# Early-fusion transformer, one core: row maxima of the short query tile in two runs of heads, and another order of loads and norms

**Profiler page.** The page is one execution under the profiler, slowest core; times in us unless marked ns, Lnnn a source line. Parts: engine busy times, 40 slices in busy tenths (PEclk is TensorE's granted clock), DMA queues, the critical chain, the costliest instruction groups (busy, mean ns, idle before and its releaser), DMA issues. The chain is left out here.

```text
span 2854.9 us, 73690 instructions
## 1 busy us (share of the span) xinstructions
PE 2516.8 (88%) x25454; PEld 1889.6 (66%) x25454; DVE 1854.3 (65%) x8085; ACT 1396.8 (49%) x3057; POOL 1018.3 (36%) x1891
## 2 busy tenths in 40 slices
PE   5699999999999999999999999999999997699955
PEld 4577777777777777777777677777777775355522
DVE  4477777777777777777777677777777775211133
ACT  1355555555555555555565556555555553111100
POOL 4344444444444444444444444444444441000000
PEclk8899999999999999999999999999999997799978
DMA  4333333333333333333333333333333331799988
GB/s 109 89 100 104 101 102 102 104 102 102 99 102 104 102 102 101 103 102 103 103 103 102 97 94 104 96 102 100 101 100 103 103 85 39 228 308 313 303 246 284
DMA packets 387358, 360.44 MB, mean 126 GB/s; under 512 B 38888, under 2 KB 352329, under 8 KB 386986
## 3 DMA queue, kind: packets, MB, share of 16 engines
q1 hardware_dynamic: 349618, 297.57, 38.4%
q10 hardware_dynamic: 37368, 58.15, 6.6%
HBM read 194.45 MB, written 40.30 MB: 82 GB/s over the span
## 5 line engine op out<-in xcount | busy, mean ns | idle before, releaser
L1060 DVE CUSTOM_DVE_ANT_0 ps<-ps,late 128x325 f32<-128x325 f32 (+2 forms) x2304 | 745.6, 394 | 5.3 <-PE ps L526 4.9
L775 ACT ACTIVATE prob<-ps 128x590 f32<-128x590 f32 x768 | 485.6, 659 | 211.5 <-PE ps L552 191.1
L486 PE MATMUL ps<-window_w,xp 120*98 120x193 f32 x2048 | 449.9, 332 | 6.1 <-DMA xp<-sides 6.1
L526 PE MATMUL ps<-kst,qst 99*128 99x325 bf16 (+2 forms) x2304 | 330.9, 253 | 81.4 <-DVE negmax L1060 79.6
L526 PEld LDWEIGHTS ps<-kst,qst 99*128 99x128 bf16 (+1 forms) x2304 | 187.0, 105 | 255.7 <-DVE negmax L1060 208.4
L1060 DVE DVE_READ_ACCUMULATOR2_ANT negmax<- 128x1 f32 (+1 forms) x2304 | 312.2, 135 | 0.0
L486 PEld LDWEIGHTS ps<-window_w,xp 120*98 120x98 f32 x2048 | 294.1, 166 | 9.5 <-issue 7.3
L729 PE MATMUL ps<-xt,wqk 97*128 97x324 f32 (+1 forms) x768 | 254.7, 455 | 1.7 <-ACT xt L775 1.7
L566 PE MATMUL ps<-prob,vaug 128*32 128x324 f32 (+2 forms) x4608 | 240.6, 342 | 0.0
L1266 POOL TENSOR_TENSOR rot<-by 128x324 f32<-128x324 f32 x64 | 56.1, 877 | 512.4 <-DVE by L1166 512.4
L545 PE MATMUL ps<-qst,kst 128*128 128x127 bf16 x768 | 173.5, 226 | 45.8 <-ACT prob L775 26.5
(11 more groups left out here) (235 smaller groups left out, 5758.7 us busy)
## 6 DMA issues: line engine op xcount, KB each, us to landing
xw<-in_x_dram SPq DMA_DIRECT2D x384, 189.0 KB
qst<-part SPq DMA_DIRECT2D x768, 60.8 KB
w<-in_L_ffn_fc_weight_dram ACTq DMA_DIRECT2D x32, 1152.0 KB, 10.2
kst<-part SPq DMA_DIRECT2D x384, 81.0 KB
w<-in_L_ffn_fc_weight_dram SPq DMA_DIRECT2D x32, 768.0 KB, 8.4
h_held<-h_new SPq DMA_DIRECT2D x64, 288.0 KB, 4.0
kst<-part SPq DMA_DIRECT2D x768, 20.2 KB
w<-in_L_ffn_fc_weight_dram SPq DMA_DIRECT2D x64, 192.0 KB, 10.7
```

Of the source, the lines that this page charges most:

```text
L486: mm = pe.matmul(ps[0:TILE, BK7, half * (D + 1):(half + 1) * (D + 1)], xp[:, q, TILE * half:TILE * (half + 1)], window_w[:, q, :], start=( ...
L526: mm = pe.matmul(ps[0:nq, bk, col:col + keys], qst[i][0:MAX_ROW, h, q0:q0 + nq], kst[i][0:MAX_ROW, h, 0:keys], start=True, stop=True)
L775: return nc.scalar.activation(out_, in_, f, **kw)
L1060: last = dve.tensor_tensor_reduce(out=ps[0:nq, bk, col:col + keys], in0=ps[0:nq, bk, col:col + keys], in1=late[0:nq, gone:gone + keys], sc ...
```

**Timings so far.**

- time, median of 3 runs: 2866.35 us (2862.84 to 2872.13)
- profiled execution: 2856.69 us, span 2854.9 us
- PE (TensorE) busy: 2516.8 us, 88%
- DVE (VectorE) busy: 1854.3 us, 65%
- ACT (ScalarE) busy: 1396.8 us, 49%
- POOL (GpSimd) busy: 1018.3 us, 36%
- store of the combine weights, 81.0 KB, issue to landing: 2.1 us (median)
- one step in steady state (from the store of `h1` at 1195.37 us to the next at 1232.03 us): 36.66 us

**Computes.**

```python
h = _L0_tok_ref(x, ...)                 # 5 shifted copies, patch norm, projection
h = jnp.concatenate([h, txt], axis=1)   # 64 x 324 x 192
# attention on layernorm(h)
q, k = _apply_rope(q, cos, sin), _apply_rope(k, cos, sin)      # 12 heads of 16
att = jnp.einsum('bhqd,bhkd->bhqk', q, k) * scale
att = jnp.where(causal, att, -jnp.inf)
att = jax.nn.softmax(jnp.concatenate([sink_col, att], -1), -1)[..., 1:]
h = h + (att @ v @ W_proj + b_proj) * rezero
# soft experts on layernorm(h)
logits = jnp.einsum('sd,btd->bst', sl, tok)
dispatch_w, combine_w = softmax(logits, -1), softmax(logits, -2)
out = h + experts(einsum(xn, dispatch_w)) combined by combine_w
```

**Change tried.**

- The maxima of the 68-row query tile leave the per-head loop. TensorE computes the scores of seven heads, then of five, into one PSUM bank (with the mask added by one matmul per run), and VectorE takes each run's maxima by one reduction. They are for image `b+1` and are placed in the tail of step `b`: the first run behind `project(0)`, the second behind `project(1)`.
- SyncE issues the first part of the stack ahead of the image. Half of the image (copy 1, five DMAs) is issued by ScalarE instead.
- On VectorE the layer-norm statistics and `xhat` of image `b+2` move ahead of `heads_out(0)` and of `disp`; on GpSimd the copy of the image's sides comes ahead of `rstd2`. ScalarE copies and stores the first half of the maxima ahead of scaling the logits.
- Embedding matmuls, strips, sums and the turn of the logits move by one head or two.

```diff
...
 QTILES = [(0, 68), (68, 128), (196, 128)]
+SHORT = QTILES[0][1]
+SHORT_HEADS = [(0, 7), (7, 12)]
 TTILES = [(0, TILE), (TILE, TILE), (2 * TILE, TXT)]
...
-EMBED_AT = [0, 1, 1, 3, 1, 0, 1, 0, 0, 2, 0, 4,
-            1, 1, 1, 0, 0, 0, 0, 0, 0, 0, 0, 0]
+EMBED_AT = [0, 1, 2, 3, 1, 1, 0, 0, 0, 2, 0, 4,
+            1, 1, 0, 0, 0, 0, 0, 0, 0, 0, 0, 0]
 EXPC = 295
...
...
                     return v.rearrange("(o d) -> o d", o=1)
+
+                def load_copy(engine, b, copy, inner=True, outer=True):
+
+                    at = b if isinstance(b, slice) else bass.ds(b, 1)
+                    xb = x[at].rearrange("o c (i r) w -> (o c) r i w", r=PATCH)
+                    top, rows, w0 = C * PATCH, xw[copy:2 * ROWS:2], 8 * copy
+                    if inner:
+                        for c in range(C):
+                            engine.dma_start(rows[c:top:C, :, 1:217], xb[c, :, :, w0:w0 + 216]).then_inc(x_in.sem, 16)
+                    if outer:
+                        engine.dma_start(rows[top:top + C, 1:GRID, 1:217],
+                                         xb[:, PATCH - 1, 0:GRID - 1, w0:w0 + 216]).then_inc(x_in.sem, 16)
+                        engine.dma_start(rows[top + C:top + 2 * C, 0:GRID - 1, 1:217],
+                                         xb[:, 0, 1:GRID, w0:w0 + 216]).then_inc(x_in.sem, 16)
...
                         x_in.wait(sp, b - 1)
-                        xb = x[one(b)].rearrange("o c (i r) w -> (o c) r i w", r=PATCH)
-                        top = C * PATCH
-                        for copy, c0, w0, wn_ in ((0, 1, 0, 216), (1, 1, 8, 216)):
-                            rows = xw[copy:2 * ROWS:2]
-                            for c in range(C):
-                                sp.dma_start(rows[c:top:C, :, c0:c0 + wn_], xb[c, :, :, w0:w0 + wn_]).then_inc(x_in.sem, 16)
-                            sp.dma_start(rows[top:top + C, 1:GRID, c0:c0 + wn_],
-                                         xb[:, PATCH - 1, 0:GRID - 1, w0:w0 + wn_]).then_inc(x_in.sem, 16)
-                            sp.dma_start(rows[top + C:top + 2 * C, 0:GRID - 1, c0:c0 + wn_],
-                                         xb[:, 0, 1:GRID, w0:w0 + wn_]).then_inc(x_in.sem, 16)
+                        load_copy(sp, b, 0)
+                        if b == 0:
+                            load_copy(sp, b, 1)
...
                     def step(b, i):
-                        if has(b + 3):
+                        if b < 0:
                             load_image(b + 3)
...
                             stack(b + 1, 1 - i, 0)
+                        if b >= 0 and has(b + 3):
+                            load_image(b + 3)
                         if has(b + 2):
...
                             max_ready.wait(pe, b, h - 1)
-                        for q, bk, col in ((2, bank, 0), (0, bank + 1, 0), (1, bank + 1, QTILES[0][1] + 1)):
+                        if h == 1:
+                            short_taken.wait(pe, b)
+                        for q, bk in ((2, bank), (1, bank + 1)):
                             q0, nq = QTILES[q]
                             keys = q0 + nq + 1
-                            mm = pe.matmul(ps[0:nq, bk, col:col + keys], qst[i][0:MAX_ROW, h, q0:q0 + nq],
+                            mm = pe.matmul(ps[0:nq, bk, 0:keys], qst[i][0:MAX_ROW, h, q0:q0 + nq],
                                            kst[i][0:MAX_ROW, h, 0:keys], start=True, stop=True)
                         mm.then_inc(s_mm.sem, 1)
+
+                    def short_scores(b, i, run):
+
+                        if run == 0:
+                            stack_in.wait(pe, b)
+                            exp_ready.wait(pe, b - 1)
+                        else:
+                            short_taken.wait(pe, b, 1)
+                        lo, hi = SHORT_HEADS[run]
+                        keys = SHORT + 1
+                        pe.matmul(ps[0:SHORT, SC + 3, 0:(hi - lo) * keys].rearrange("p (h k) -> p h k", k=keys),
+                                  ident_b[0:SHORT, 0:SHORT], short_mask[:].unsqueeze(1).broadcast_to((SHORT, hi - lo, keys)),
+                                  start=True, stop=False, skip_group_check=True)
+                        for h in range(lo, hi):
+                            col = (h - lo) * keys
+                            mm = pe.matmul(ps[0:SHORT, SC + 3, col:col + keys], qst[i][0:MAX_ROW, h, 0:SHORT],
+                                           kst[i][0:MAX_ROW, h, 0:keys], start=False, stop=True, skip_group_check=True)
+                        mm.then_inc(short_mm.sem, 1)
...
                                     mm.then_inc(l_mm.sem, 1)
-                            if front and h == 5:
+                            if front and h == 6:
                                 square_strips(b + 2)
...
                                 maxima(b, 0)
-                            if moe and h == 10:
+                            if moe and h == 11:
                                 mt_ready[0].wait(pe, b, apart=True)
...
                             todo = todo[EMBED_AT[NH + h]:]
-                            if front and h == 2:
+                            if front and h == 1:
                                 square_sums(b + 2)
...
                             project(0)
+                        if mid:
+                            short_scores(b + 1, 1 - i, 0)
                         if att:
...
                             project(1)
+                        if mid:
+                            short_scores(b + 1, 1 - i, 1)
                         if att:
...
                                ACT.Copy).then_inc(v_ready.sem, 1)
+                        if b > -3 and has(b + 3):
+                            x_in.wait(act, b + 2)
+                            sides_ready.wait(act, b + 2)
+                            load_copy(act, b + 3, 1, outer=False)
                         if moe:
...
                             split(b + 1, 1, p2_ready)
+                        if b > -3 and has(b + 3):
+                            load_copy(act, b + 3, 1, inner=False)
+                        if att:
+                            mt_mm.wait(act, b, 1)
+                            max_in[0].wait(act, b - 1)
+                            fn(mt[0][:], ps[0:PARTS * NH // 2, BK6, :].bitcast(BF16)[:, 0:T], ACT.Copy
+                                ).then_inc(mt_ready[0].sem, 1)
+                            store_maxima(b, i, 0)
                         if moe:
...
                             last.then_inc(l_scaled.sem, 1)
-                        if att:
-                            mt_mm.wait(act, b, 1)
-                            max_in[0].wait(act, b - 1)
-                            fn(mt[0][:], ps[0:PARTS * NH // 2, BK6, :].bitcast(BF16)[:, 0:T], ACT.Copy
-                                ).then_inc(mt_ready[0].sem, 1)
-                            store_maxima(b, i, 0)
                         if moe:
...
                         dve.memset(late[:, 0:KEYS - 128], 0.0)
+                        dve.memset(short_mask[:, 0:1], 0.0)
+                        dve.tensor_copy(short_mask[:, 1:SHORT + 1], causal_f[0:SHORT, 0:SHORT])
                         dve.tensor_copy(late[:, KEYS - 128:KEYS], causal_f)
...
+                    def short_maxima(b, run):
+
+                        if run == 0:
+                            mpart_ready.wait(dve, b - 1)
+                        lo, hi = SHORT_HEADS[run]
+                        keys = SHORT + 1
+                        short_mm.wait(dve, b, run + 1)
+                        dve.tensor_reduce(negmax[0:SHORT, 0, lo:hi], ps[0:SHORT, SC + 3, 0:(hi - lo) * keys].rearrange(
+                            "p (h k) -> p h k", k=keys), AX.X, ALU.max, negate=True).then_inc(short_taken.sem, 1)
+
                     def heads_out(b, g):
...
                     def step(b, i):
-                        moe, att, front = has(b - 1), has(b), has(b + 2)
+                        moe, att, mid, front = has(b - 1), has(b), has(b + 1), has(b + 2)
                         for h in range(NH):
...
                                 bank = SC + 2 * (h % 2)
-                                if h == 0:
-                                    mpart_ready.wait(dve, b - 1)
                                 s_mm.wait(dve, b, h + 1)
-                                for q, bk, col in ((2, bank, 0), (0, bank + 1, 0), (1, bank + 1, QTILES[0][1] + 1)):
+                                for q, bk in ((2, bank), (1, bank + 1)):
                                     q0, nq = QTILES[q]
...
                                     last = dve.tensor_tensor_reduce(
-                                        out=ps[0:nq, bk, col:col + keys], in0=ps[0:nq, bk, col:col + keys],
+                                        out=ps[0:nq, bk, 0:keys], in0=ps[0:nq, bk, 0:keys],
                                         in1=late[0:nq, gone:gone + keys], scale=-1.0, scalar=-MASKED, op0=ALU.add, op1=ALU.min,
...
                                 last.then_inc(z_ready.sem, 1)
```

(46 more changed lines are left out.)

**After the run.** The kernel now needs 1.4% more time.

The changed kernel takes 2911.05 us (median of four runs, 2898.72 to 2918.1) against 2865.43 us before: the ratio is 1.0144, 95% interval 1.0102 to 1.0186. It is slower by 1.4%, outside the predicted range of 2785 to 2895 us and on the other side.

The account below looks back on a forecast made before the run. VectorE was taken to pace TensorE in the first phase, with TensorE nearly full in the second and the tail. Terms -1.5 - 0.4 + 0.8 + 0.5 = -0.6 us a step, 64 steps, gave 2835 us, range 2785 to 2895.

Parts of the forecast that it names:

- The short tile is 2.3 us of VectorE on the path: First phase: removing each head's 68-row reduction frees 2.3 us a step on VectorE, of which about 1.5 us survives.
- ScalarE's image issues hold the store of the maxima: First phase: ScalarE's five image DMAs precede the maxima store the second phase awaits, so about 1.5 of 2.3 us survives.
- The earlier patch norm takes 0.4 us off TensorE's wait for `xhat`: Moving the patch norm earlier shortens TensorE's wait for xhat by some 0.4 us a step.
- The tail grows by 0.8 us: Tail: the added VectorE reductions and 14 more short TensorE matmuls ahead of the heads cost together about 0.8 us a step.
- The stack lands at 29.0 us and costs a wait of 0.5 us: Tail: the last stack piece lands near 1224.4 us, the first short run wants it at 1223.8: about 0.5 us wait.
- The other side, 2905 us: Stack DMAs slowed by ScalarE's issues land 2 us late; a step grows 0.6 us; slower by over 0.3%: chance 0.29.

**Why the kernel became slower, and where the prediction went wrong.**

The main cause is one wait. The first short run stands in the tail on TensorE's queue and needs the next image's complete query and key stack, whose last DMA lands only 29.0 us behind the store of `h1`. TensorE would be ready at about 28.0 us. It waits 1.0 to 1.1 us a step, and with it the turn of the heads, the projection and the next `h1`, whose store opens the next round of the same DMA queue. With that wait alone taken away (the runs read a stack that had already landed) the kernel took 2820 us instead of 2911 us, 1.5% under the kernel before.

- **The short tile is 2.3 us of VectorE on the path.** Right as an amount of work: a head's pitch on VectorE fell to 0.71 us. As a gain it was oversized. The prediction let 1.5 us of it survive; the second phase began 0.95 us earlier than with the tile put back in the loop and all else as changed (13.23 against 14.18 us), and at `project(0)` only 0.41 us was left. Freed of the tile, VectorE waits in the first phase for TensorE's scores, 31.4 us in 38 steps where it was 2.3 us in the kernel before, so it is not alone on the path there. In the second phase VectorE waits for the text load, 33.5 us in 38 steps against 8.9 us in 39 with the tile in the loop (50.8 us in 38 before the change); the text stands behind the image on SyncE's queue, and with SyncE's half of the image left out it was issued 3.6 us earlier and `project(0)` came 0.65 us earlier.
- **ScalarE's image issues hold the store of the maxima.** Right in mechanism and size: the prediction took 0.8 us off for them (2.3 to 1.5 us), and with these issues left out the store came 0.63 us and the second phase 0.80 us earlier. The time stayed at 2911 us, as the wait for the stack took the gain up.
- **The earlier patch norm takes 0.4 us off TensorE's wait for `xhat`.** Right in mechanism, undersized. That wait was 21.4 us in 39 steps before, 0.55 us a step, and none of it is left after the change. With the tile in its old place and everything else as changed, the turn of `xhat` came 0.68 us earlier than before, the step was 0.66 us shorter in the median, and the kernel took 2807 us, 0.978 of before. This is the largest gain in the change, though the run carries the moved DMAs and the moved embedding matmuls too, and none of these was measured alone.
- **The tail grows by 0.8 us.** Right: `project(0)` to the last projection takes 7.88 us with the short runs and no wait, and 7.12 us without them.
- **The stack lands at 29.0 us and costs a wait of 0.5 us.** This is the step that failed: the wait was 1.0 to 1.1 us. The landing came out right (the short run starts at 29.03 us), in part by luck: the prediction's own terms, 1225.63 - 3.6 + 2.1, give 28.8 us behind the store, and the piece took 2.27 us where 2.1 was assumed. What was made of the landing failed. TensorE's need was put at 28.4 us, taken from one sampled step whose heads were turned at 29.90 us, where the median is 29.18; it was ready at 28.0. The need was reckoned against a phase shortened by 1.5 us, while the sum took off 1.9 us. And once TensorE waits for a DMA that the last step's end set off, gains ahead of the wait do not count at all: the step is the landing, 29.0 us, plus the old tail of 6.7 us, plus 0.8 us of new work, 36.5 us. That had to be set beside a typical step. The sampled step of 36.66 us was a long one; the median of 43 steps was 35.94 us. So the prediction's own terms give +0.6 us a step, and the profile shows +0.69 us. In the form of the prediction's sum it is -1.12 us gained up to `project(0)`, where 1.9 was counted, +1.05 us of wait, where 0.5 was counted, and +0.76 us of tail.
- **The other side, 2905 us.** Its outcome came true and its condition did not: it wanted the DMAs to land 2 us late, and they landed on time.

The Trainium skill, "DMA: Bandwidth & Descriptors", in its section "Anatomy of one DMA", puts a fixed cost of about 2.0 us on a DMA, mostly completion (its figure is for GpSimd's path). The trace agrees in size: 2.27 us from the start of the last stack issue to TensorE's start. Its section "Rules for kernel authors" says to issue a DMA early and wait on its semaphore late. The change issued the stack 3.6 us earlier and moved the need for it some 7 us ahead, from the next step's first scores (34.9 us behind the store of `h1`) to the tail (28.0 us).

Two things stay open. Without the wait the short runs in the tail took 2820 us and in the loop 2807 us, so the batched form gains nothing here; whether it would with the text load ahead of the image was not tried. And the gain of the other order is only in part accounted for: 0.55 us a step is the wait for `xhat`, and the rest was not parted among the other moves.

**What to carry to other kernels.**

When a change moves the use of a DMA's data to an earlier place, follow the DMA back to what sets its issue off. If that is the end of the last round, the round can't be shorter than queue time, landing and what follows the use; work that sum out first, against the median round and not one sampled round, and only then count gains ahead of the wait. Undo the parts of a bundled change one by one: here a reordering worth 2.2% was hidden under a new wait, whose removal alone gave back 91 us.

**What was unexpected of the hardware.**

A short wait of TensorE is followed, in some steps, by a stretch at the lower clock, which costs more than the wait. In the kernel before, 7 of the 60 steps begun before 2300 us hold such a fall of the granted clock from 2.4 to 1.2 GHz; they take 38.2 us on average, the others 36.0 us. Each of the seven falls begins 26.4 to 28.0 us behind the step's first store, where TensorE waits for `xhat` or just behind. In the changed kernel 11 of 58 steps have a fall (39.1 against 36.6 us), and nine of these begin at 29.4 to 31.4 us, behind the wait for the stack (the other two at 21.6 and 23.6 us). One of them: TensorE waits 2.26 us for the stack, until 1629.44 us, and from 1630.1 to 1633.5 us the granted clock is 0.50.

With the short runs on a stack that had landed, one such step has a fall, and with the tile back in the loop none has. These counts are of one profiled execution of each kernel, and give an estimate of the clock's share. With the stack landed, that execution is 2918.1 - 2814.0 = 104 us shorter: 68 us are the delay itself and some 25 us clock (ten falls fewer, 2.5 us each). Between before and after (2856.7 and 2918.1 us, 61 us) some 12 us are clock, and between before and the tile in the loop (46 us) some 16 us. That the wait brings the fall is argued from where the falls stand and from their going with the waits; no run was made for it.

Longer waits go with a lower mean. In the stretch from 600 to 2000 us the granted clock was 0.99 before and after the change and 1.00 on the landed stack; with both image halves on SyncE it was 0.92. The row of that last stretch (us; busy time of PE, PEld, DVE, ACT, POOL; granted clock, DMA share, GB/s):

```profile
600.00:2000.00 1400.00, 1218.06 (x12381) 953.69 (x12378) 866.14 (x3392) 728.79 (x1593) 509.10 (x983) 0.92 0.33 89
```

At 2.4 GHz as full speed that is a mean between the two levels, 1.2 and 2.4 GHz, in a kernel whose TensorE stood waiting 113.8 / 33 = 3.4 us in each step for VectorE's copies of the heads' outputs alone. So part of the 3172 us, and likewise of the 3096 us with the short runs at the head of the next step (0.94 in the same stretch), is the clock and not the wait itself; how much was not parted.
